# Local attention without loops, weights turned by transfers, and landmark stages with a shared weight region

### What is the reference?

```python
q, k, v = split_heads(rope(x @ w_qkv + b_qkv))              # 32 heads of 16, blocks of 64 tokens
out_local = causal_softmax(q k^T * scale, per block) @ v
lmf = softmax(pool_q k^T * scale, per block) @ v            # 16 landmarks per element, 256 rows in all
lq, lk, lv = split(lmf @ w_lm_qkv + b_lm_qkv)
lmf = lmf + masked_softmax(lq lk^T * scale) @ lv @ w_lm_out + b_lm_out
l2q = lmf @ w_l2t_q + b_l2t_q
lmf = lmf + (softmax(l2q k^T * scale, per block) @ v) @ w_l2t_out + b_l2t_out
gk, gv = split(lmf @ w_lm_kv + b_lm_kv)
out = (1 - gate) * out_local + gate * (masked_softmax(q gk^T * scale) @ gv)
h = h + out @ w_out + b_out
h = h + (silu(q_act(h') @ q_w(w_gate).T) * (q_act(h') @ q_w(w_up).T) -> q_act) @ q_w(w_down).T
```

### What was edited?

1. Local attention. The loops over 15 elements on all five engines are written out. The rounded weight blocks (now one bf16 tile with three parts) are turned by transposing transfers that SyncE issues after the store of a tile's output, straight into their places; the transposes on TensorE and their evictions on ScalarE are gone.
2. One region of SBUF holds the weights of local attention and later those of the landmark stages. The weights and biases of landmark attention are loaded into it in the last element of local attention; those of landmark keys during landmark attention, together with the keys and values of the first two elements for the stage between them.
3. In landmark attention the maxima of the next pass are taken before the outputs of the current one, the scores two passes ahead follow the outputs on TensorE, and all four evictions of the transposed weights are ScalarE's.

```diff
 def attention_local(nc, A, K, h_s, q_s, k_s, v_s, o_s):
-        w = sb("w", [P, KC, 3 * D + H])
+        w = K.weights(0, 3 * D + H)
-        qg, qu, qd = sb("qg", [P, D], BF16), sb("qu", [P, D]), sb("qd", [P, D], BF16)
-        qq = (qg, qu, qd)
+        qq = sb("qq", [P, 3, D], BF16)
...
         # SyncE, in element(i), tile T
+                    if last and T == 1:
+                        sp.wait_ge(q_p.sem, q_p.upto(t))
+                        bias = A["L0_attn_b_lm_qkv"]
+                        sp.dma_start(K.weights(0, 3 * D), A["L0_attn_w_lm_qkv"].rearrange("(c p) n -> p c n", p=P)
+                                     ).then_inc(K.s_lm, 16)
...
                     sp.wait_ge(o_r.sem, o_r.upto(t))
                     sp.dma_start(row(o_s), o[:, T]).then_inc(o_out[T].sem, 16)
+                    for u in (range(2), range(2, 3))[T]:
+                        sp.wait_ge(wq_r.sem, wq_r.upto(i, u + 1))
+                        sp.dma_start_transpose(weight_targets(i)[u], qq[:, u]).then_inc(wt_in[u].sem, 16)
-            with sp.Fori(0, BATCH - 1) as i:
+            for i in range(BATCH - 1):
                 element(i)
...
         # GpSimd, after the rounding of unit u
-                    pool.wait_ge(wt_p.sem, wt_p.upto(n - 1, u + 1))
+                    pool.wait_ge(wt_in[u].sem, wt_in[u].done(n, 1))
...
         # ScalarE, in element(i)
-                    if T == 1:
-                        weights_out(i, 1, 4)
...
-                    weights_out(i, 2 * T, 6)
...
         # TensorE, in element(i)
-                    if T == 1:
-                        weights(i, 1, 4)
...
-                    pe.wait_ge(wt_r.sem, wt_r.upto(i, 1) if T else wt_r.done(i, 1))
...
-                    if not last:
-                        pe.wait_ge(xT_r.sem, xT_r.upto(t + 2))
-                    weights(i, 2 * T, 6)
...
 def landmark_attention(nc, A, K, k_s, v_s):
-            sp.dma_start(w[:], A["L0_attn_w_lm_qkv"].rearrange("(c p) n -> p c n", p=P)).then_inc(s_w, 16)
...
+            for i in range(2):
+                sp.dma_start(K.lt_k[:, i].rearrange("p t c d -> p t (c d)"),
+                             k_s[2 * i:2 * i + 2].rearrange("a p d -> p a d")).then_inc(K.s_lt[i], 16)
+                sp.dma_start(K.lt_v[:, i], v_s[2 * i:2 * i + 2].rearrange("a p d -> p a d")).then_inc(K.s_lt[2 + i], 16)
+            sp.wait_ge(s_v_p, 2)
+            sp.dma_start(K.weights(0, D), A["L0_attn_w_l2t_out"].rearrange("(c p) n -> p c n", p=P)
+                         ).then_inc(K.s_lk, 16)
+            sp.dma_start(K.weights(D, 2 * D), A["L0_attn_w_lm_kv"].rearrange("(c p) n -> p c n", p=P)
+                         ).then_inc(K.s_lk, 16)
...
         # VectorE
+            maxima(0)
+            for n in range(4):
+                if n < 3:
+                    maxima(n + 1)
+                outputs(n)
...
         # TensorE
             scores(0)
+            scores(1)
             for n in range(4):
-                if n < 3:
-                    scores(n + 1)
                 for g in range(4):
                     pe.wait_ge(s_exp, 4 * n + g + 1)
...
                 ins.then_inc(s_pv, 1)
+                if n < 2:
+                    scores(n + 2)
...
 def landmark_keys(nc, A, K, gv_s):
-        wo, wkv = sb("wo", [P, KC, D]), sb("wkv", [P, KC, 2 * D])
+        wo, wkv = K.weights(0, D), K.weights(D, 2 * D)
-            sp.dma_start(wo[:], A["L0_attn_w_l2t_out"].rearrange("(c p) n -> p c n", p=P)).then_inc(s_w, 16)
-            sp.dma_start(wkv[:], A["L0_attn_w_lm_kv"].rearrange("(c p) n -> p c n", p=P)).then_inc(s_w, 16)
...
 class Kept:
+    def weights(self, first, cols):
+        return self.w[:, KC * first:KC * (first + cols)].rearrange("p (c n) -> p c n", c=KC)
+
+    def shared_weights(self, nc, ctx):
+        self.w = ctx.enter_context(nc.sbuf_tensor("w", [P, KC * (3 * D + H)], F32))
+        self.lm_b = ctx.enter_context(nc.sbuf_tensor("lm_b", [P, 2 * KC + D], F32))
```

More of the change, by code:

```diff
@@ L620, in attention_local @@
         wq_in, wx_r, wv_r, we_r = count("wq_in", 48), count("wx"), count("wv"), count("we")
-        wq_r, wt_p, wt_r = count("wq", 3), count("wtp", 3), count("wtr", 3)
+        wq_r = count("wq", 3)
+        wt_in = [count(f"wt_in{u}", 16) for u in range(3)]
         s_pw = sem("s_pw")
@@ L633, in weight_targets @@
                     K.wdT[:, bass.ds((n // 4) * KC, KC), bass.ds((n % 4) * P, P)])
-        def half_bank(bank):
-            return ps[:, bank, 0:D // 2].bitcast(BF16)
         blocks = lambda x: x.rearrange("p (k s) -> p k s", s=QB)
@@ L665, in tokens @@
                              ).then_inc(hx_in[T].sem, 16)
-            wq_in.credit(sp)
+            for q in (wq_in, *wt_in):
+                q.credit(sp)
             def weights(n):
@@ L683, in element @@
                     row = lambda x: x[bass.ds(t, 1)].rearrange("a p d -> (a p) d")
+                    if last and T == 1:
[3 more added lines that the diff above has]
+                                     ).then_inc(K.s_lm, 16)
+                        sp.dma_start(K.lm_b[:, 0:2 * KC], bias[0:2 * D].rearrange("(c p) -> p c", p=P)
+                                     ).then_inc(K.s_lm, 16)
+                        sp.dma_start(K.lm_b[:, 2 * KC:], bias[2 * D:].partition_broadcast(P)).then_inc(K.s_lm, 16)
                     sp.wait_ge(v_r.sem, v_r.upto(t))
@@ L707, in _ @@
                 sp.wait_ge(q.sem, q.upto(BATCH + 1))
-            sp.wait_ge(wq_in.sem, wq_in.upto(BATCH - 1))
+            for q in (wq_in, *wt_in):
+                sp.wait_ge(q.sem, q.upto(BATCH - 1))
         @block.gpsimd
@@ L740, in rounded @@
                     ls(pool.tensor_tensor(qv[:, u], qv[:, u], qe[:, u], ALU.subtract))
-                    pool.wait_ge(wt_p.sem, wt_p.upto(n - 1, u + 1))
-                    pool.tensor_tensor(blocks(qq[u][:]), blocks(qv[:, u]), spread(qback[:, 16 * u:16 * u + 16]),
+                    pool.wait_ge(wt_in[u].sem, wt_in[u].done(n, 1))
+                    pool.tensor_tensor(blocks(qq[:, u]), blocks(qv[:, u]), spread(qback[:, 16 * u:16 * u + 16]),
                                        ALU.mult).then_inc(wq_r.sem, 1)
@@ L760, in element @@
                 ls.end()
-            with pool.Fori(0, BATCH - 1) as i:
+            for i in range(BATCH - 1):
                 element(i)
@@ L767, in _ @@
         def _(act):
-            for q in (xn_r, xT_r, vs_r, v_r, tg_r, qT_r, kT_r, kbd_r, exp_r, pt_a, wt_r, bk_r, bq_r, bv_r):
+            for q in (xn_r, xT_r, vs_r, v_r, tg_r, qT_r, kT_r, kbd_r, exp_r, pt_a, bk_r, bq_r, bv_r):
                 q.credit(act)
@@ L803, in paired_values @@
                 ins.then_inc(v_r.sem, 1)
[L805 to L810, removed]
             def key_bias():
@@ L863, in element @@
                         key_bias()
[L864 to L867, removed]
+                        act.wait_ge(qT_r.sem, qT_r.upto(t))
                         query_bias()
@@ L895, in element @@
                         value_bias()
-            with act.Fori(0, BATCH - 1) as i:
+            for i in range(BATCH - 1):
                 element(i)
@@ L1031, in element @@
                     ls.end()
-            with dve.Fori(0, BATCH - 1) as i:
+            for i in range(BATCH - 1):
                 element(i)
@@ L1038, in _ @@
         def _(pe):
-            for q in (xt_p, vg_a, vg_b, k_p, q_p, qT_p, kT_p, s_p, pt_p, pv_p, wt_p):
+            for q in (xt_p, vg_a, vg_b, k_p, q_p, qT_p, kT_p, s_p, pt_p, pv_p):
                 q.credit(pe)
@@ L1065, in values @@
                 project(ps[:, 3, 0:half], T, slice(gate0 + H, 3 * D + H)).then_inc(vg_b.sem, 1)
[L1067 to L1076, removed]
             for bank in (2, 3, 5, 4):
@@ L1167, in element, with landmark_attention @@
                     ins.then_inc(pv_p.sem, 1)
-            with pe.Fori(0, BATCH - 1) as i:
+            for i in range(BATCH - 1):
                 element(i)
             element(BATCH - 1, True)
-def landmark_attention(nc, A, K, L):
+def landmark_attention(nc, A, K, k_s, v_s):
     ctx = ExitStack()
@@ L1186, in landmark_attention @@
         ident = c("ident")
-        w, wo, wq = sb("w", [P, KC, 3 * D]), sb("wo", [P, KC, D]), sb("wq", [P, KC, D])
-        bqk, bo, bq = sb("bqk", [P, 2 * KC]), sb("bo", [P, KC]), sb("bq", [P, KC])
-        bv = sb("bv", [P, D])
+        w, wo, wq = K.weights(0, 3 * D), sb("wo", [P, KC, D]), sb("wq", [P, KC, D])
+        bqk, bv = K.lm_b[:, 0:2 * KC], K.lm_b[:, 2 * KC:]
+        bo, bq = sb("bo", [P, KC]), sb("bq", [P, KC])
         kpar = sb("kpar", [P, 2])
@@ L1201, in landmark_attention @@
         ps = ctx.enter_context(nc.psum_tensor("la_ps", [P, 8, 512], F32))
-        s_w, s_w2 = sem("w_in"), sem("w2_in")
+        s_w, s_w2 = K.s_lm, sem("w2_in")
         s_set, s_qk_p, s_qk, s_kbd, s_v_p, s_v = (sem(n) for n in ("set", "qkp", "qkc", "kbdc", "vp", "vc"))
-        s_s, s_mx, s_sub, s_exp, s_pt, s_pta, s_ptd, s_pv, s_rd, s_lo = (sem(n) for n in (
```

(87 more changed lines are left out.)

### What did one profiled run look like?

The page is one execution under the profiler, slowest core; times in us unless marked ns, Lnnn a source line. Parts: engine busy times, 40 slices in busy tenths (PEclk is TensorE's granted clock), DMA queues, the critical chain, the costliest instruction groups (busy, mean ns, idle before and its releaser), DMA issues. The chain is left out here.

```text
span 1776.3 us, 33180 instructions
## 1 busy us (share of the span) xinstructions
PE 1508.6 (85%) x11568; PEld 1007.3 (57%) x11568; DVE 1307.3 (74%) x2414; ACT 1022.3 (58%) x2579; POOL 561.2 (32%) x584
## 2 busy tenths in 40 slices
PE   2177739999999999999958776679999589999997
PEld 2177726766776677667646755456666334444443
DVE  8999836777777777777614255169999579999997
ACT  7799627888778887888722133056776232333232
POOL 0000014445444444454400000025555523333333
PEclk8555569999999999999976689889999899999999
DMA  2022251222222222222230065345555124444443
GB/s 59 1 60 60 59 168 67 100 97 77 77 101 77 89 77 97 100 77 77 85 131 1 0 221 188 111 138 163 163 163 163 60 66 104 98 102 100 107 96 89
DMA packets 189649, 171.82 MB, mean 97 GB/s; under 512 B 120064, under 2 KB 121728, under 8 KB 189568
## 3 DMA queue, kind: packets, MB, share of 16 engines
q1 hardware_dynamic: 189568, 170.80, 32.7%
HBM read 94.21 MB, written 59.77 MB: 87 GB/s over the span
## 5 line engine op out<-in xcount | busy, mean ns | idle before, releaser
L1057 PE MATMUL al_ps<-al_w,al_xT 128*128 128x512 f32 (+2 forms) x1024 | 352.0, 498 | 0.0
L1057 PEld LDWEIGHTS al_ps<-al_w,al_xT 128*128 128x128 f32 x1024 | 192.6, 193 | 127.4 <-issue 107.3
L2184 POOL TENSOR_TENSOR ff_zq<-ff_z,ff_back 128x1024 bf16<-128x1024 fp8e4 x64 | 122.4, 1912 | 225.8 <-DVE ff_z L2207 225.8
L442 PE MATMUL tk_ps<-tk_w,tk_l 128*128 128x64 f32 x512 | 113.0, 422 | 79.5 <-DVE tk_w L411 52.4
L442 PEld LDWEIGHTS tk_ps<-tk_w,tk_l 128*128 128x128 f32 x512 | 110.4, 332 | 82.1 <-issue 82.1
L2151 ACT ACTIVATE ff_sg<-ff_gate 128x1024 f32<-128x1024 f32 x64 | 65.6, 1025 | 149.1 <-PE ff_gate L2230 149.1
L739 POOL TENSOR_TENSOR al_qv<-al_qv,al_qe 128x512 f32<-128x512 f32 x48 | 62.0, 1291 | 248.7 <-PE al_ps L1130 248.7
L2249 PE MATMUL ff_acc<-wdT,ff_zT 128*128 128x512 bf16 x512 | 122.5, 383 | 5.5 <-DMA ff_zT<-ff_zq 5.5
L2230 PE MATMUL ff_up<-wuT,xqT 128*128 128x512 bf16 x512 | 121.6, 380 | 3.0 <-DVE ff_z L2199 3.0
L2230 PE MATMUL ff_gate<-wgT,xqT 128*128 128x512 bf16 x512 | 121.9, 381 | 0.7 <-ACT ff_sg L2151 0.7
L993 DVE TENSOR_REDUCE al_mx<-al_ps 128x32 f32<-128x2048 f32 x32 | 73.3, 2292 | 58.1 <-PE al_ps L1130 58.1
(11 more groups left out here) (311 smaller groups left out, 3413.3 us busy)
## 6 DMA issues: line engine op xcount, KB each, us to landing
al_hx<-h_s SPq DMA_DIRECT2D x36, 256.0 KB, 2.7
o_s<-al_o SPq DMA_DIRECT2D x32, 272.0 KB, 2.1
h_s<-tk_w SPq DMA_DIRECT2D x16, 512.0 KB, 3.8
v_s<-al_v SPq DMA_DIRECT2D x32, 256.0 KB, 2.1
k_s<-al_kT SPq DMA_DIRECT2D x32, 256.0 KB, 2.4
q_s<-al_qT SPq DMA_DIRECT2D x32, 256.0 KB, 2.6
lt_kT<-k_s SPq DMA_DIRECT2D x16, 512.0 KB, 4.6
lt_v<-v_s SPq DMA_DIRECT2D x16, 512.0 KB, 3.6
```

The costliest lines, as they stand in the source:

```text
L442: ins = pe.matmul(o, L[:, u, 0, t], R[:, u, t], start=True, stop=True)
L1057: ins = pe.matmul(out, xT[:, T, k], w[:, k, cols], start=False, stop=True, skip_group_check=True)
L2184: pool.tensor_tensor(zq[:, u].rearrange("p (k s) -> p k s", s=QB), z8[:, u].rearrange("p (k s) -> p k s", s=QB), back[:, u, :, None].to_br ...
```

### What were the times without the change?

| | us |
|---|---|
| median of 3 runs | 1784.9 (1778.79 to 1786.39) |
| profiled execution, its own time | 1778.12 |
| its span in the trace | 1776.3 |
| TensorE busy in the span | 1508.6 (85%) |
| VectorE busy | 1307.3 (74%) |
| ScalarE busy | 1022.3 (58%) |
| GpSimd busy | 561.2 (32%) |

### What happened to the run time?

The edit saved 2.6% of the run time.

The changed kernel takes 1735.45 us (median; 1733.49 to 1740.32) where the kernel before takes 1785.64 us in the same comparison (1778.79 to 1786.68). The ratio is 0.974, with a 95% interval of 0.9713 to 0.9767: 46 us less (42 to 51). The prediction was 1741 us.

The account below looks back on a forecast made before the run. The prediction took TensorE to bound local attention and loads to hold up the landmark stages. 15 - 2 + 10 + 12 + 2 + 5 = 42 us off 1784.9 gave 1743, less 2 for the clock 1741 us, between 1724 and 1760.

Parts of the forecast that it names:

- 10 + 12 = 22 us: Landmark stages: weights and biases issued a stage earlier arrive in time; 10 and 12 us counted, the phase change remaining.
- TensorE to be the bound: Local attention: TensorE is busy throughout the steady middle, with no wait seen before its matmuls.
- three groups of weight transposes: Local attention: removing them from TensorE saves about 1.1 us per element, 18 us over 16 elements.
- other waits to take back part of the 18 us: Local attention: the softmax chain has only some tenths of a microsecond of slack, so 15 us is counted.
- the 15: Local attention: us counted of the 18 for the removed transposes, since part may come back as other waits.
- The 2 us for the last transfer: End of local attention: the last transfer now follows the last store, which costs about 2 us.
- the strongest way to a slower kernel: Local attention's straight code leaves TensorE short of instructions: 4 us in each of 15 elements, 60 us, 1801 us; slower 0.05.
- 2 us for its first keys: Start of the token stage: the key load that costs 1.67 us goes, counted as 2 us.
- 5 us for the new order: Landmark attention: the order pays only in the fourth pass, where TensorE waits 4.58 us for exponentials; about 5 us.
- 2 us on shorter idles: TensorE: shorter idles may spare it some time at the lower clock, put at 2 us.

### Why was the prediction right?

The main cause is the loads, about half of the gain. In the kernel before, TensorE stood still for 16.51 us before the first landmark projection and for 14.92 us before the projections of landmark keys, both times until a transfer landed. With the loads issued a stage or more earlier these idles are 5.76 and 2.92 us, and both now end with the phase change, the barrier and set-up between two stages. With the loads put back at the start of their own stages and all else changed, both waits were back and the kernel took 1759.3 us instead of 1735.45 us: 24 us between the medians, and 22 us of the 46 by the ratios to the kernel before (0.9863 against 0.974). The prediction counted 10 + 12 = 22 us for them. The Trainium skill, in "DMA: Bandwidth & Descriptors", section "Rules for kernel authors", says to issue a transfer early and to wait for it late, so that its fixed cost overlaps with the work between; these two waits agree.

Local attention is the second part. The prediction took TensorE to be the bound there, and it is busy for 240.00 of 240.00 us in the steady middle (400 to 640 us) of both kernels. It offered 1.1 us per element for three groups of weight transposes, 18 us in all, of which it counted 15, less 2 for the last transfer. Two tiles took 19.52 + 20.00 us before and take 19.30 + 19.30 us now, so 0.92 us per element came through, and the whole stretch shrank by 14.8 us (651.09 to 636.33 us). The rest was given back in each tile behind the landmark sums. In the kernel before these started as the next line shows, and the transposes followed at 603.98 us, 0.84 us later:

```profile
603.14 1.00 PE L522 MATMUL al_ps<-ap_pT,al_v 128*128 128x64 f32 x8
```

Now the outputs stand in the place of the transposes, and they follow 0.94 us after the start of the sums. The prediction had expected other waits to take back part of the 18 us; the trace shows no wait there, so the 15 was right by its size and not by its reason, and the cause of the 0.10 us stays open. The 2 us for the last transfer were too many: with the transposing transfers TensorE's idle before the first landmark projection was 5.76 us, and with the transposes kept on TensorE and the loads just as early it was 5.24 us, so it cost about 0.5 us. The timed runs agree with the size of local attention's part: with the old local attention in the changed kernel the time was 1748.62 us, 13 us more, and with the changed local attention alone in the kernel before the ratio was 0.9911, 16 us less. The interval of the second figure, 12 to 20 us, holds the first.

That TensorE would run short of instructions in the written-out code was named as the strongest way to a slower kernel. It did not come: with the loops written out and the transposes kept on TensorE, the tiles took 19.52 and 20.00 us in turn, as in the loop. Nor do the loops themselves cost anything there that the runs show; written out, that kernel took 1752.26 us against 1748.62 us with loops, within their intervals.

The token stage (landmarks from tokens) was counted with 2 us for its first keys. From the stage's first matmul to its first scores it was 1026.59 - 1023.01 = 3.58 us and is 990.11 - 988.28 = 1.83 us, so the gain is 1.75 us. But the stretch as a whole, with the wait for the next weights at its end, shrank by 11.3 us and not by the 12 + 1.75 us that its two ends gained. Its middle grew by 2.5 us: one element waited 1.14 us for keys, the clock fell afterwards, and that element took 6.57 us from its scores to the next where one with no wait takes 4.23 us. The windows view of the changed kernel (stretch, length, busy time of TensorE, its weight loads, VectorE, ScalarE and GpSimd with instruction counts, then granted clock, DMA share and GB/s) shows it:

```profile
1011.00:1018.00 7.00, 4.98 (x62) 3.53 (x61) 4.61 (x10) 2.80 (x12) 0.00 (x0) 1.00 0.66 213
1018.00:1025.00 7.00, 6.86 (x66) 5.42 (x70) 3.19 (x6) 2.04 (x10) 0.00 (x0) 0.50 0.33 109
1025.00:1030.00 5.00, 5.00 (x66) 4.03 (x61) 3.19 (x6) 1.77 (x10) 0.00 (x0) 0.68 0.55 200
```

TensorE is busy for 6.86 of 7.00 us at half of its clock, on a single element. In the second trace of the changed kernel this stage took 87.93 us, 4.9 us more than in the first, with two such falls (to 0.50 from 1000 to 1011 us, and to 0.64 from 1040 to 1050 us): they come and go from run to run, and in the five traces that have this stage as changed, loads included, it took 78.54 to 87.93 us.

Landmark attention is the term that was mis-sized. The prediction read a wait of 4.58 us before the fourth pass and counted 5 us for the new order, and it put 2 us on shorter idles that spare TensorE its lower clock. The stretch shrank by 10.2 us in the trace (106.99 to 96.76 us). The windows view of the whole stretch, in the kernel before, in the changed kernel, and in the changed kernel with the old order put back alone:

```profile
916.02:1023.01 106.99, 90.08 (x424) 72.16 (x425) 35.83 (x67) 19.01 (x34) 0.58 (x2) 0.73 0.06 18
891.52:988.28 96.76, 84.92 (x425) 67.21 (x425) 31.10 (x62) 22.89 (x42) 0.58 (x2) 0.79 0.23 79
891.11:991.53 100.42, 83.50 (x424) 65.37 (x424) 36.45 (x70) 18.88 (x34) 0.58 (x2) 0.80 0.22 77
```

The time in which TensorE is not busy fell from 16.91 to 11.84 us, 5.1 us, and the old order brings it back, to 16.92 us: that is the 5 us of the new order, as forecast. The busy time fell by 5.2 us, with the granted clock at 0.79 instead of 0.73, where the forecast had 2 us; this part is not the order's, for with the old order put back the clock was 0.80 and the busy time 83.50 us. Nor is it shown to be the loads': with the changed local attention alone, so with the old order and the late loads, the busy time was 84.84 us at 0.77, and the 90.08 us may be chance of the one trace of the kernel before. The windows view of the kernel before by its four passes shows where both lie:

```profile
940.00:957.30 17.30, 13.70 (x86) 11.06 (x84) 7.06 (x13) 3.50 (x6) 0.00 (x0) 0.69 0.00 1
957.30:971.50 14.20, 12.29 (x69) 9.80 (x69) 6.98 (x13) 3.51 (x6) 0.00 (x0) 0.62 0.00 0
971.50:989.20 17.70, 12.27 (x68) 9.76 (x68) 10.45 (x16) 4.17 (x8) 0.00 (x0) 0.60 0.00 1
989.20:1001.70 12.50, 10.66 (x48) 10.18 (x48) 3.35 (x9) 2.85 (x5) 0.00 (x0) 0.50 0.00 0
```

And of the changed kernel:

```profile
915.00:932.70 17.70, 14.15 (x88) 11.15 (x88) 10.33 (x15) 6.79 (x12) 0.00 (x0) 0.71 0.56 194
932.70:943.90 11.20, 9.33 (x68) 7.04 (x68) 5.65 (x10) 4.49 (x8) 0.00 (x0) 0.80 0.00 0
943.90:956.70 12.80, 12.06 (x69) 9.64 (x69) 4.77 (x5) 4.25 (x8) 0.00 (x0) 0.63 0.00 1
956.70:966.70 10.00, 8.31 (x50) 7.93 (x50) 1.75 (x10) 2.39 (x4) 0.00 (x0) 0.67 0.00 0
```

The third row is 4.9 us shorter because the wait at its end, before the fourth pass, is gone. The second and the fourth are 3.0 and 2.5 us shorter with about the same number of matmuls: their granted clock is 0.80 and 0.67, where it was 0.62 and 0.50. The fourth pass of the kernel before ran wholly at 1.2 GHz behind the 4.58 us wait; but that wait need not be the reason, since with the old order put back the fourth pass stood behind a wait of 4.59 us and had 0.67 again. The Trainium skill, in "TensorE: Matmul & The Clock Gate", section "Part 1: The HAM clock gate", gives TensorE two clocks, 1.2 and 2.4 GHz, chosen by its recent work, and says that how many matmuls run at the lower one varies between runs of one kernel. The outputs of a pass agree: the same 32 matmuls took 6.98 us at the granted clock of 0.50, in the fourth pass of the kernel before, and 3.75 us at 1.00, in the second pass of the changed kernel.

What the order is worth in the timed runs is not settled. In the three traces with the old order, landmark attention took 106.99, 103.00 and 100.42 us; in the five with the new one it took 95.97 to 97.27 us. So the new order is faster in every trace, by 3 to 11 us, and steadier. But with the old order alone put back, the kernel took 1733.02 us (ratio 0.9717) where the changed kernel was measured at 0.974 and 0.9727: the time does not confirm a gain, and its intervals, 0.004 to either side, would hide one of some microseconds. So 22 us for the loads and 13 for local attention leave some 11 of the 46 us that no part put back by itself brought out. They appear between two other kernels: the one with the changed local attention alone (0.9911) and the one with all but the two early loads (0.9863) differ by the order and the early first keys, and by 9 us, give or take about as much. That the order pays more behind a long idle than behind a short one would explain both figures, but no run shows it clear of its interval.

### What carries over to other kernels?

Where a program is a row of stages behind barriers, look first for the idle of the main engine at each stage's start: here the releaser named was a transfer that could be issued a stage earlier, because its target had room, and the whole wait but the phase change came back, 22 us of 46. Small work on the engine that bounds a stage is worth most of its own time when another unit can do it (0.92 of 1.1 us per element); writing the loops out was worth nothing by itself where the engine's queue never ran dry. A stretch whose TensorE clock moves between its two levels should be judged by several traces, and its idle apart from its busy time: the 5 us of idle went with the new order and came back with the old one, while the 5 us of busy time came with the clock and did not go back with it.

### What did the runs show of the hardware?

A bias row that is spread over 128 partitions by one transfer held SyncE's queue for 5.57 us in the kernel before and for 5.85 us in the changed one. In the kernel before it was what the first landmark projection waited for last, though not by much: it landed 10.1 us after its issue at 905.86 us, and the 3 MB of weights 10.3 us after theirs at 904.74 us. A transposing transfer of 128x512 in two-byte numbers landed 2.4 to 2.5 us after its issue (medians of the three weights), and its issue took 1.23 to 1.26 us of SyncE; with 48 of them beside the other traffic the store of the outputs took 2.2 us from issue to landing, from 2.1 us. And the granted clock of landmark attention did not follow the idle ahead of it alone: with the new order it was 0.81 after an idle of 17.41 us and 0.79 after 5.76 us, and with the old order 0.73 and 0.77 after 16.51 and 17.33 us and 0.80 after 5.78 us.
